# The MLP pass of a graph network picks 2 of 16 source columns on TensorE instead of gathering them

## The edit

The MLP pass now gathers 14 columns for each of its 194 full chunks, as the layer passes do, and TensorE picks the other two. The pieces:

```diff
-            return WG if pass_ < 3 and v < NF else cols(v) // SQ
+            return WG if v < NF else cols(v) // SQ
...
+                    par(pick_w[at, :, :], I["L1_gnn_W1"][0:F, :].rearrange("f (h k) -> f h k", h=2))
...
             with eng.Fori(1, NI - 1) as i:
                 for k in range(NB):
                     load_mlp(i * NB + k, k % 2)
+                    load_pick(3, i * NB + (k + 1), (k + 1) % 2)
...
+            def pick_rows_of(layer, v, b, o):
+                need(eng, E["onehot"], v + (layer * (NF + 1) + 1))
+                need(eng, E["mask"], v + layer * NF)
+                for a in range(KG):
+                    js = [j for j in range(KJ) if KR * j + 4 * a < NT]
+                    for j in js:
+                        for part in range(3):
+                            last = eng.matmul(o[a], split[part][:, (KR * j + 4 * a) * F:(KR * j + 4 * a + 4) * F],
+                                              onehot[b][:, j * PN:(j + 1) * PN], start=(j + part == 0), stop=(j == js[-1] and part == 2))
...
-                restart_row(b, cols(v)).then_inc(M["pr"], 1)
+                eng.matmul(p_rx[:, 0:c], qsel[0:NQ, :], r_in[b][:, 0:c], start=True, stop=True).then_inc(M["pr"], 1)
+                if full:
+                    need(eng, E["mask"], v + (3 * NF + 1))
                 for h in range(2):
                     need(eng, M["pre"], v * 2 + (h - 1))
-                    eng.matmul(p_hid[h][:, 0:cols(v)], w_hid[:, h, :], xe_t[b][:, 0:cols(v)], start=True, stop=True).then_inc(M["phid"], 1)
+                    last = eng.matmul(p_hid[h][:, 0:c], w_hid[:, h, :], xe_t[b][:, 0:c], start=True, stop=not full)
+                    for q in range(NQ if full else 0):
+                        for a in range(KG):
+                            last = eng.matmul(view(p_hid[h], WG, [[W, SQ], [1, PK]], parts=SQ, p0=q * SQ), pick_w[:, h, :],
+                                              masked[:, a * PN + q * PQ:a * PN + (q + 1) * PQ], start=False, stop=(a == KG - 1))
+                    last.then_inc(M["phid"], 1)
...
+            with eng.Fori(1, NF // 2 - 1) as i:
                 for b in range(2):
                     front(i * 2 + b, b)
                     back(i * 2 + (b - 1))
+                    pick_rows_of(3, i * 2 + (b + 2), b, p_pickx)
...
+            for k in range(NB):
+                v_.memset(gx[k][:, WG:W, :], 0.0)
             node(3)
+            for b in range(2):
+                eng.wait_ge(D[f"tst{b}"], TST[b][4])
+            n = NT * F
+            lk(v_.tensor_copy(split[0][:, 0:n], h_back))
+            lk(v_.tensor_tensor(rest, h_back, split[0][:, 0:n], ALU.subtract))
+            lk(v_.tensor_copy(split[1][:, 0:n], rest))
+            v_.tensor_tensor(split[2][:, 0:n], rest, split[1][:, 0:n], ALU.subtract).then_inc(E["split"], 1)
...
             def mlp(i, k, more=True):
+                if ahead:
+                    make_onehots(3, v + 3, 1 - b)
...
                 if more:
                     rows(v + 1, 1 - b)
+                if ahead:
+                    mask(v + 2, b)
                 need(eng, M["pv"], v + 1)
```

More of the change, by code:

```diff
@@ L265, in build @@
         p_quad = view(pick, PQ0, [[1, PQ]])
+        p_pickx = [view(bank[1], a * PN, [[1, PN]]) for a in range(KG)]
         S = {n: sem("q_" + n) for n in (
@@ L767, in picks @@
                 def picks(i, k):
[L768 to L777, removed]
+                    pick_rows_of(layer, i * NB + k, k % 2, p_pick)
                 def quads(i, k):
@@ L837, in back @@
                 last.then_inc(M["pv"], 1)
+            eng.wait_ge(E["split"], 4)
+            pick_rows_of(3, 0, 0, p_pickx)
+            pick_rows_of(3, 1, 1, p_pickx)
             front(0, 0)
+            pick_rows_of(3, 2, 0, p_pickx)
             front(1, 1)
             back(0)
-            with eng.Fori(1, NC // 2 - 1) as i:
+            pick_rows_of(3, 3, 1, p_pickx)
+            assert NF % 2 == 0
+            with eng.Fori(1, NF // 2 - 1) as i:
                 for b in range(2):
@@ L845, in _ @@
                     back(i * 2 + (b - 1))
-            for b in range(2):
-                front(NC - 2 + b, b)
-                back(NC - 3 + b)
+                    pick_rows_of(3, i * 2 + (b + 2), b, p_pickx)
+            for v in range(NF - 2, NC):
+                front(v, v % 2)
+                back(v - 1)
             back(NC - 1)
@@ L1368, in node_tile, with make_onehots, keep_rows @@
                     v_.tensor_tensor(x1_nm[:, at:at + T, :], zt, view(row2, 0, [[1, T], [0, F]]), ALU.mult).then_inc(D["xn"], 1)
+            def make_onehots(layer, v, b):
+                need(eng, E[f"lp{b}"], (v - b) * 8 + (layer * (NF // 2 + 1 - b) * 16 + 16))
+                need(eng, E["pick"], v + (layer * NF - 1))
+                for j in range(KJ):
+                    last = v_.tensor_scalar(onehot[b][:, j * PN:(j + 1) * PN], pick_in[b][:, 0:PN], pick_c[:, j:j + 1], None, ALU.is_equal)
+                last.then_inc(E["onehot"], 1)
+            def keep_rows(layer, v, b, rows_):
+                need(eng, E["pick"], v + (layer * NF + 1))
+                v_.scalar_tensor_tensor(masked, pick_in[b][:, PN:(1 + KG) * PN], pick_r[:, 0:1], view(rows_, 0, [[1, KG * PN]]),
+                                        ALU.is_equal, ALU.mult).then_inc(E["mask"], 1)
             per_node()
@@ L1388, in onehots @@
                 def onehots(i, k):
[L1389 to L1401 removed]
+                    make_onehots(layer, i * NB + k, k % 2)
+                def mask(i, k):
+                    need(eng, E["quad"], i * NB + (layer * NF + k))
+                    keep_rows(layer, i * NB + k, k % 2, pick)
                 def turn(i, k):
@@ L1509, in mlp @@
                 c, w = cols(v), cols(v) // SQ
+                ahead = type(i) is not int or i < NI - 1
+                if ahead:
+                    make_onehots(3, v + 3, 1 - b)
                 for h in range(2):
@@ L1526, in mlp @@
                 v_.transpose(view(o_sb[b], 0, [[F, w], [1, SQ]]), view(s_b[b], 0, [[1, w], [w, SQ]])).then_inc(M["out"], 1)
+            make_onehots(3, 0, 0)
+            make_onehots(3, 1, 1)
+            mask(0, 0)
+            make_onehots(3, 2, 0)
             rows(0, 0)
+            mask(1, 1)
             for k in range(NB):
```

48 lines of the change are left out of this document (28 added, 20 removed).

## What the kernel has to compute

```python
h = _gat(x, edge_index, W1, ...)          # three attention layers
h = _gat(h, edge_index, W2, ...)
out = _gat(h, edge_index, W3, ...)
...
def _L1_gnn_ref(x, edge_index, edge_attr, W1, b1, W2, b2):
    rol, col = (edge_index[0], edge_index[1])      # source, target
    e_feat = jnp.concatenate([x[rol], x[col], edge_attr], axis=-1)
    h = jax.nn.relu(e_feat @ W1 + b1)              # W1 is 96 x 64
    v = h @ W2 + b2                                # W2 is 64 x 32
    x_cand = jax.ops.segment_max(v, col, num_segments=num_nodes)
    return jnp.maximum(x_cand, x[:, -v.shape[-1]:])
...
x = _layernorm(x + _L0_gnn_ref(x, ...), axis=-1)   # x1 in what follows
x = _layernorm(x + _L1_gnn_ref(x, edge_index, edge_attr_32, ...), axis=-1)
```

## Baseline

| What | Value |
|---|---|
| Median of 3 timed runs | 15426.45 us (15425.19 to 15426.95) |
| Profiled execution, its own time | 15387.48 us |
| Span of its records | 15385.7 us |
| PE, DVE, ACT, POOL busy | 10480.9, 11579.2, 2258.3, 11551.5 us |
| Share of the span | 68%, 75%, 15%, 75% |
| Gathers of the layer passes, of the MLP pass | 8211 and 3125 |
| Mean TensorE clock | 0.735 of full |
| First and last gather of the MLP pass | 11336.8 and 15236.4 us |

### One profiled run, no edit

How to read it: one execution, slowest core, us unless ns; L and a number is a source line. 1 busy time by engine, 2 the same in 40 slices (tenths; PEclk the granted TensorE clock), 3 DMA queues, 4 the chain that set the end, 5 groups by cost and what they waited for, 6 DMA issues and landing times. The chain is left out here.

```text
span 15385.7 us, 196544 instructions
## 1 busy us (share of the span) xinstructions
PE 10480.9 (68%) x60946; PEld 6288.0 (41%) x60946; DVE 11579.2 (75%) x19983; ACT 2258.3 (15%) x5329; POOL 11551.5 (75%) x12165
## 2 busy tenths in 40 slices
PE   3988888884688888888288888888623333333332
PEld 2655555552455555555155555555401111111110
DVE  5988888886688888888398888888744444444445
ACT  2111111111111111111011111111111111111110
POOL 6777777777777777777777777777777777777777
PEclk6888888886788888788587888788756666666665
DMA  2222222221111111111111111111122222222222
GB/s 78 79 73 73 73 73 73 73 73 52 33 42 42 42 42 42 42 42 42 24 44 42 42 42 42 42 42 42 40 68 79 80 79 78 79 80 78 78 79 56
DMA packets 687478, 896.02 MB, mean 58 GB/s; under 512 B 243586, under 2 KB 465528, under 8 KB 674348
## 3 DMA queue, kind: packets, MB, share of 16 engines
q0 software_dynamic: 389520, 253.75, 9.4%
q1 hardware_dynamic: 184700, 415.75, 7.9%
q10 hardware_dynamic: 113184, 225.69, 3.9%
HBM read 543.59 MB, written 350.67 MB: 58 GB/s over the span
## 5 line engine op out<-in xcount | busy, mean ns | idle before, releaser
L649 POOL DMA_INDIRECT g<-table,idx x8211 | 7791.7, 949 | 2548.7 <-issue 2389.2
L775 PE MATMUL pick<-dt_,nodebuf 128*128 128x256 bf16 x45396 | 5653.3, 291 | 376.6 <-DVE dt_ L1393 376.6
L775 PEld LDWEIGHTS pick<-dt_,nodebuf 128*128 128x128 bf16 x45396 | 4696.6, 105 | 1269.7 <-issue 473.9
L649 POOL DMA_INDIRECT g<-tablex,idx x3125 | 2948.5, 944 | 952.3 <-issue 952.3
L755 PE MATMUL bank<-ad,ad_sel 4*128 4x512 f32 (+1 forms) x2352 | 1730.6, 869 | 1170.3 <-DVE adf L1419 1169.9
L836 PE MATMUL bank<-d_b,w_out 128*128 128x512 f32 (+1 forms) x784 | 727.9, 1084 | 2460.0 <-ACT d_b L1046 2460.0
L1393 DVE TENSOR_SCALAR dt_<-dt_,pick_c 128x256 bf16<-128x256 uint16 x7605 | 1576.1, 300 | 586.3 <-DMA dt_<-pickrow 583.9
L1515 DVE STREAM_TRANSPOSE bank<-g 128x512 f32<-128x512 f32 x196 | 142.1, 725 | 1940.3 <-DMA g<-tablex,idx 1940.3
L836 PEld LDWEIGHTS bank<-d_b,w_out 128*128 128x128 f32 x784 | 230.4, 324 | 2894.2 <-ACT d_b L1046 2761.3
L755 PEld LDWEIGHTS bank<-ad,ad_sel 4*128 4x128 f32 x2352 | 505.3, 236 | 1781.4 <-DVE adf L1419 1341.7
L765 PE MATMUL bank<-h_sb,w_as 128*128 128x512 f32 x1176 | 1135.7, 1066 | 106.8 <-DVE h_sb L1409 106.8
(11 more groups left out here) (261 smaller groups left out, 10350.3 us busy)
## 6 DMA issues: line engine op xcount, KB each, us to landing
state<-o_sb ACTq DMA_DIRECT2D x582, 288.0 KB
g<-table,idx POOLq DMA_INDIRECT x8211
dt_<-pickrow SPq DMA_DIRECT2D x585, 192.0 KB
auxx<-wide SPq DMA_DIRECT2D x97, 1056.0 KB
xd_in<-auxx SPq DMA_DIRECT2D x194, 512.0 KB
xe_t<-in_edge_attr SPq DMA_DIRECT2D x196, 256.0 KB
g<-tablex,idx POOLq DMA_INDIRECT x3125
vmax<-o_sb ACTq DMA_DIRECT2D x194, 256.0 KB, 2.0
```

Source lines behind the costliest of these rows:

```text
L649: eng.indirect_dma_start(o, None, t[:, :], bass.IndirectOffsetOnAxis(ap=idx[k][:, j:j + 1], axis=0)).then_inc(e_g[k][j // (W // 2)], 16)
L775: last = eng.matmul(p_pick[a], split[part][:, (KR * j + 4 * a) * F:(KR * j + 4 * a + 4) * F], onehot[b][:, j * PN:(j + 1) * PN], start=(j ...
```

## Expected

POOL's unbroken gathers were taken to bound the MLP pass; -484.3 + 16.1 + 7.9 = -460.3 us, from a median of 15426.5 to 14966 us. Own range 14938 to 14985, chance 0.74.

## Timing with the edit

Faster: a run takes 3.0% less time than it did.

| | before | after |
|---|---|---|
| median of the timed runs, us | 15426.7 (15425.19 to 15427.13, 4 runs) | 14967.52 (14964.82 to 14967.79, 4 runs) |
| ratio, 95% interval | | 0.9702 (0.969 to 0.9714) |
| profiled execution, us | 15387.48 | 14967.74 |
| its span, us | 15385.7 | 14965.8 |
| POOL, DVE, PE busy | 75%, 75%, 68% | 75%, 82%, 80% |

A forecast was written before the change was run, and what follows sets the result against it.

The forecast's parts named there:

- 388 gathers of POOL less: MLP pass: 2 of 16 gathers fall away in each of 194 chunks, at 1.2482 us each, 484.3 us less.
- 16.1 us for the rest at the layer passes' pace: MLP pass: the 2737 remaining gathers each take 0.0059 us more, mostly from running beside DVE's 13 comparisons; +16.1 us.
- 7.9 us for the split beside POOL's scatters: Ahead of the MLP pass: DVE's splitting of x1 into three parts stretches three POOL scatters, +7.9 us on the path.
- 39 us between profile and median: Whole kernel: the median of timed runs stood 39 us above the profiled execution; assumed the same after the change.
- Loop (a): MLP pass, mask to mask through DVE and the pick row's load: 15.8 us a chunk, under POOL's 17.56.
- Loop (b): MLP pass, mask to mask through PE's picks, restart matmul, ACT's copy and DVE: 15.0 to 15.9 us a chunk.
- Loop (d): PE's whole work per MLP chunk: 13.9 us at full clock, 15.9 taken, 26.7 at half clock; clock expected near 0.8.
- Writes in runs of two: MLP pass: 16 small products written with gaps into `p_hid` cost at most what eight contiguous ones do, 0.9 us allowed.
- The start of the pass: MLP pass: DVE's first read of gathers comes up to 50 us later, covered by POOL's 70 us of free buffers.
- A loop slower than POOL: Rival, chance 0.14: late pick row or slow small products make an MLP chunk 18.3 us, 15110 us in all.
- The clock at 0.62: Rival, chance 0.06: TensorE's clock stays low in the MLP pass, 22.0 us a chunk, 15828 us in all.
- Comparisons that stop POOL for their whole length: Rival, chance 0.03: DVE's comparisons halt POOL for all 2.65 us, 20.1 us per MLP chunk, 15464 us in all.

## Afterwards

### Why the prediction was right

**The forecast** was 14966 us; the median came out at 14967.5, and the forecast case (POOL at its own pace) is the one that happened. What the sum explains is the difference, -460.3 us forecast and -459.2, -459.4 and -462.9 us measured on three occasions. That the time itself agrees to 1.5 us is in part luck, as the same program took 14935.0 and 14925.9 us on other occasions. Point by point:

- *388 gathers of POOL less, 484.3 us, and 16.1 us for the rest at the layer passes' pace.* Right: 468.5 us between first and last gather against 468.2, 1.2541 us each. That the comparisons are the reason was argued from one row; it is shown by taking 12 of 13 away: 15.5 us of gathers, 14.2 us of time.
- *7.9 us for the split beside POOL's scatters.* Right in size: 8.1 in the stretched scatters of the first profile; the start of the pass was 3.9 to 7.9 us later. All the additions with all sixteen gathers cost 21.4 us, where these two terms give 21.5.
- *39 us between profile and median, carried over.* Right. Executions of one kernel differ by up to this, and the difference of the two kernels doesn't. (The lower end of the forecast's own range, 14938, is 4 us off: without a price for comparisons and split the sum is 15426.5 - 484.3 = 14942.)
- *Loop (a), 15.8 us.* First right, then a little small. In the opening, where POOL is ahead, masks start at 11413.65, 11429.43 and 11445.23 us, 15.8 apart. In a long pass bound by it, it took 16.05: the row's wait is 2.9, the term "some 2.5 us". The margin under POOL was 1.5 us and not 1.8.
- *Loop (b), 15.0 to 15.9 us.* 14.8 at full clock and 16.5 in chunks with 10.02 us of picks. The forecast took 9.3 us at the slow end, the layer passes' mix; single chunks are slower.
- *Loop (d) and the clock, "near 0.8".* Wrong in size, and it cost nothing: it was 0.92. The step that was off is "PE will be about as busy as there", read as the same clock. The passes of the changed kernel are busy alike, 87% and 83% of the window, and were granted 0.79 and 0.92. At 0.92 loop (d) is 13.3 / 0.92 + 0.6 = 15.1 us.
- *Writes in runs of two at no more than eight contiguous products.* Right: 0.45 us. The rule of the Trainium skill, page PSUM — Partial Sum Buffer, section "Specifications (TRN2)", that a non-contiguous pattern slows matmuls significantly, is not borne out by these small products: their 6208 matmuls have a median of 219 ns with little spread, where the shortest of the layer passes' contiguous ones of the same shape (L786 of the kernel before) took 216. No run here has longer matmuls with such gaps. The rows of the small products:

```profile
L853 PE MATMUL pick<-nodebuf,pick_w x6208: 219/219/316, 11409.5 to 14770.6; 128*32 128x64 f32 x194
```

- *The start of the pass, up to 50 us later, covered by 70.* Right: DVE's first read of gathers stands 45 us behind the first gather, where DVE's start of the pass before stood 11 us behind it, so 34 us later, and POOL waited 0.3 us in all.

**The rivals.** *A loop slower than POOL* had its mechanism right (the row lands behind the burst, DVE waits) and 1.5 us of margin in the way; with 12 gathers it is what happens. *The clock at 0.62* did not come: once the pass runs, PE waits at most 3.8 us for a mask, and the clock rose to 0.92. *Comparisons that stop POOL for their whole length* did not happen in this kernel, 0.08 us of 2.67, and did in its strided variant, 7.2 of 7.62. The rule of the Trainium skill, page SBUF — State Buffer, section "Who interferes with whom", has the other engine stand still for the whole of an instruction in a two-port mode. The strided comparisons (7.2 of 7.6 us) and the split (8.1 of its 10.4 us) come near that, the plain comparisons (0.08 of 2.67) don't. Whether each of these forms runs in such a mode, no run here shows. The changed kernel compares in the very form that the earlier trace rows had shown to cost 0.07 us, so the small chance was sound for it; the strided variant shows how little that row says of any other form.

### What to carry to other kernels

Where one engine issues without a break, count its instructions and take their pace from a stage in which the same neighbours run; then write out each loop of the other engines from one mask to the next and see how far under that pace it lies. Removing work from the pacing engine pays only down to the next loop: here 14 columns to 12 would give 253 us with the pick row loaded last and 487 with it first, a reordering that is worth nothing at 14. A long or strided VectorE instruction beside GpSimd's DMA issue can be charged to GpSimd for most of its length; cut it or move it, and measure its form, as even the pieces still cost a third here.

### What was not expected of the hardware

- The same comparison over 256 two-byte columns takes 0.28 us in order and 0.95 us with its columns interleaved at a distance of 128. The records of neighbours overlap: 13 take 2.67 and 7.62 us. In the chunk shown the strided ones hold POOL's issue for 0.55 us each, the others for 0.006.
- The split's long subtractions hold POOL's issue as its casts do, and cutting all four steps into 14 pieces takes away two thirds of the 31 us and not all.
- PE's granted clock was 0.79 in layer passes with PE 87% busy, 0.92 in the MLP pass at 83%, 0.89 with 16 gathers at 77% and 1.00 with 115 picks at 93%. The busy share of a stretch did not tell its clock.
- The same program ran 0.2% faster on other occasions, 15426.7 and 15388.8 to 15396 us, and the changed kernel with it (14967.5 and 14925.9 to 14935.0); the ratio stayed between 0.9700 and 0.9702.
